# Strip of head 0 loaded and lowered in the norm and projection, with a loop of five on TensorE

## The diff under test

The strip buffer of head 0 lives over both phases. Its load is issued from SyncE's queue behind the other loads of the norm and projection phase, and VectorE lowers it in four operations behind its last projection; in the attention phase, GpSimd neither loads nor lowers it, and waits for strips are counted accordingly. TensorE's seven written-out rounds become a loop of five and two written out. The two phases run under one clean-up. [SW is 2775, STRIP0 1331, KT 121, SPLIT 64.]

```diff
@@ -78,8 +78,17 @@
     return n + NC
 
 
+LOOPED = 5
 BAND_AT = {1: (0,), 2: (1, 2)}
 STEPS_AT = {3: (0, 1, 2, 3), 4: (4, 5, 6, 7), 5: (8, 9, 10, 11), 6: (12, 13, 14, 15)}
+
+
+class FirstStrip:
+
+    def __init__(self, nc, ctx):
+        sb = lambda name, shape: ctx.enter_context(nc.sbuf_tensor(name, shape, DTS["fp32"]))
+        self.strip = sb("strip0", [KT, SW])
+        self.loaded, self.lowered = nc.alloc_semaphore("f_loaded"), nc.alloc_semaphore("f_lowered")
 
 
 def norm_and_project_phase(nc, m):
@@ -150,6 +159,9 @@
             load([(m.w[:, split_at:], m.inputs["w"][:, split_at:]), (m.ident[:, :], m.inputs["ident"]), (m.den_sel[:, :], m.inputs["den_sel"]),
                   (m.head_mask[:, :], m.inputs["head_mask"]), (m.score_b[:, :], m.inputs["score_b"])], s_rest)
 
+            src = bass.AP(m.inputs["line"].tensor, KT - 1, [[GLEN - 1, KT], [1, SW]])
+            sp.dma_start(m.first.strip[:, :], src).then_inc(m.first.loaded, 16)
+
             def store_band(s):
 
                 sp.wait_ge(s_band, s + 1)
@@ -231,7 +243,11 @@
             norm(0)
             spread_deviation(0)
             pe.wait_ge(s_weights, 16)
-            for b in range(B - 1):
+            with hinted_loop(nc, pe, 0, LOOPED) as b:
+                norm(b + 1)
+                project(b)
+                spread_deviation(b + 1)
+            for b in range(LOOPED, B - 1):
                 norm(b + 1)
                 project(b)
                 spread_deviation(b + 1)
@@ -440,6 +456,13 @@
                 for h in STEPS_AT.get(b, ()):
                     step(h)
             project(B - 1)
+            dve.wait_ge(m.first.loaded, 16)
+            edge = STRIP0 + KT
+            for n, (p, w, a, z, side) in enumerate(((0, KT, 0, STRIP0, m.left), (0, SPLIT, STRIP0, SW, m.right), (SPLIT, KT, STRIP0, edge, m.left), (SPLIT, KT, edge, SW, m.right))):
+                part = m.first.strip[p:w, a:z]
+                if n:
+                    dve.wait_ge(m.first.lowered, n)
+                nc.vector.tensor_scalar(part, part, side[p:w, 0:1], None, ALU.subtract).then_inc(m.first.lowered, 1)
 
 
 NU = H * B
@@ -490,7 +513,7 @@
         values = [sb(f"values{j}", [KT, NT, 32], fp32) for j in range(SLOTS)]
         ident3 = sb("ident3", [3 * SUB, SUB], bf16)
         probs = sb("probs", [KT, 2, T], fp32)
-        strip = [sb(f"strip{i}", [KT, SW], fp32) for i in range(2)]
+        strip = [m.first.strip, sb("strip1", [KT, SW], fp32)]
         edges = sb("edges", [KT, 2], fp32)
         tops = [sb(f"tops{i}", [KT, NT, NH], fp32) for i in range(2)]
         shift = sb("shift", [KT, NT], fp32)
@@ -545,7 +568,7 @@
                 nc.gpsimd.tensor_copy(edges[:, 0:1], m.left[0:KT, bass.ds(h, 1)]).then_inc(edges_in, 1)
                 nc.gpsimd.tensor_copy(edges[:, 1:2], m.right[0:KT, bass.ds(h, 1)]).then_inc(edges_in, 1)
                 wait_alone(pool, edges_in, 2 * h + 2, passed["pool"])
-                wait_alone(pool, strip_in[i], pair * (16 * PARTS) + 16 * PARTS, passed["pool"])
+                wait_alone(pool, strip_in[i], pair * (16 * PARTS) + 16 * PARTS * i, passed["pool"])
                 for n, (p, w, a, z, side) in enumerate(((0, KT, 0, STRIP0, 0), (0, SPLIT, STRIP0, SW, 1), (SPLIT, KT, STRIP0, edge, 0), (SPLIT, KT, edge, SW, 1))):
                     part = strip[i][p:w, a:z]
                     if n:
@@ -589,9 +612,6 @@
                     i, b, j = k // B, k % B, k % SLOTS
                     h, u = pair * 2 + i, pair * (2 * B) + k
                     load(u, h, b, j)
-                    if first and k == 0:
-                        take_steps_off(0, h, pair)
-                        pool.wait_ge(strip_ready[0], 4)
                     if not (first and k < 2):
                         split_shift(u - 2, (k - 2) % SLOTS)
                     if not (last and i):
@@ -605,8 +625,7 @@
                             wait_alone(pool, strip_ready[1 - i], (pair + i) * 4 + 4, passed["pool"])
                     pad(u, j)
 
-            for part in range(PARTS):
-                load_strip(0, 0, part)
+            pool.sem_inc(edges_in, 2)
             two_heads(0, first=True)
             with hinted_loop(nc, pool, 1, H // 2 - 1) as pair:
                 two_heads(pair)
@@ -709,7 +728,8 @@
                         dve.wait_ge(turned_ready, u + 2)
                         dve.sem_inc(strip_used, 1)
 
-            dve.wait_ge(strip_ready[0], 4)
+            dve.sem_inc(strip_ready[0], 4)
+            dve.wait_ge(m.first.lowered, 4)
             maximum(0, 0, 0, range(LATE))
             with hinted_loop(nc, dve, 0, H // 2 - 1) as pair:
                 two_heads(pair)
@@ -836,6 +856,15 @@
                 unit(pair * 2 + 2, 0)
             unit(NU - 1, 1)
             copy_result(NU - 1, 1)
+
+
+def encoder_phases(nc, m):
+
+    ctx = ExitStack()
+    with ctx:
+        m.first = FirstStrip(nc, ctx)
+        norm_and_project_phase(nc, m)
+        attention_phase(nc, m)
 
 
 def context_phase(nc, m):
@@ -2080,7 +2109,7 @@
 
 
 
-PHASES = [norm_and_project_phase, attention_phase, context_phase,
+PHASES = [encoder_phases, context_phase,
           target_attention_phases, target_forward_phase, last_attention_phase]
 
 
```

## What the kernel has to compute

```python
n = _ln(ctx, n1_s, n1_b)                         # (8, 1444, 128)
q, k, v = n @ wq.T + bq, n @ wk.T + bk, n @ wv.T + bv   # 16 heads of 8
scores = einsum('bhqd,bhkd->bhqk', q, k) / sqrt(8)
scores = scores + bias[None]                     # bias[h, q, k] depends on k - q alone
out = einsum('bhqk,bhkd->bhqd', softmax(scores), v)
```

## Where the time went without the edit

| | us |
|---|---|
| median of 3 runs | 4749.02 (4748.15 to 4760.29) |
| the profiled execution's own time | 4751.24 |
| its span in the trace | 4749.6 |
| TensorE busy in the span | 4313.1 (91%) |
| VectorE busy | 3543.7 (75%) |
| ScalarE busy | 3013.6 (63%) |
| GpSimd busy | 1347.6 (28%) |

### Profiler output for the unedited kernel

The page is one execution under the profiler, slowest core; times in us unless marked ns, Lnnn a source line. Parts: engine busy times, 40 slices in busy tenths (PEclk is TensorE's granted clock), DMA queues, the critical chain, the costliest instruction groups (busy, mean ns, idle before and its releaser), DMA issues. The chain is left out here.

```text
span 4749.6 us, 186179 instructions
## 1 busy us (share of the span) xinstructions
PE 4313.1 (91%) x70882; PEld 2343.0 (49%) x70882; DVE 3543.7 (75%) x7486; ACT 3013.6 (63%) x5440; POOL 1347.6 (28%) x2290
## 2 busy tenths in 40 slices
PE   5659999999999999999999999999988886799968
PEld 1225555555555555555555555555544434534436
DVE  6658888888898888888888888888852224677522
ACT  2327777777777777777777777777763331134422
POOL 5643232332323323233332323323212123200000
PEclk7769999999999999999999999999999996689978
DMA  5531111111121111112111121111113323101012
GB/s 140 157 87 47 45 44 44 42 48 41 42 51 39 45 44 45 48 37 49 43 47 41 41 51 38 45 45 45 32 58 123 101 82 78 40 25 30 21 42 66
DMA packets 204278, 259.66 MB, mean 55 GB/s; under 512 B 121036, under 2 KB 162428, under 8 KB 203379
## 3 DMA queue, kind: packets, MB, share of 16 engines
q0 software_dynamic: 91136, 145.97, 12.0%
q1 hardware_dynamic: 112370, 102.51, 8.0%
HBM read 183.82 MB, written 61.86 MB: 52 GB/s over the span
## 5 line engine op out<-in xcount | busy, mean ns | idle before, releaser
L679 DVE CUSTOM_DVE_ANT_0 a_ps<-a_ps,strip 121x722 f32<-121x722 f32 (+1 forms) x3072 | 2747.0, 931 | 383.3 <-PE a_ps L730 267.9
L819 ACT ACTIVATE probs<-b_ps 121x482 f32<-121x482 f32 (+3 forms) x4608 | 2471.5, 571 | 718.1 <-PE b_ps L748 404.5
L745 PE MATMUL b_ps<-queries,keys 111*32 111x482 bf16 (+3 forms) x18432 | 1808.5, 368 | 65.3 <-PE o_ps L759 39.1
L730 PE MATMUL a_ps<-keys,queries 108*32 108x361 bf16 (+1 forms) x24576 | 1551.2, 322 | 57.8 <-DMA v_in<-d_v 30.0
L759 PE MATMUL o_ps<-probs,values 121*32 121x361 f32 x12288 | 1227.3, 467 | 2.3 <-issue 1.9
L730 PEld LDWEIGHTS a_ps<-keys,queries 108*32 108x32 bf16 (+1 forms) x24576 | 582.5, 96 | 655.2 <-DVE tops L679 384.9
L745 PEld LDWEIGHTS b_ps<-queries,keys 111*32 111x32 bf16 (+1 forms) x18432 | 548.8, 96 | 523.6 <-ACT probs L819 306.9
L748 PE MATMUL b_ps<-band,ident 96*32 96x284 bf16 (+40 forms) x8704 | 653.4, 246 | 0.2 <-issue 0.2
L562 POOL DMA_DIRECT2D queries<-d_qp x384 | 223.7, 583 | 1264.0 <-PEq L789 1218.9
L759 PEld LDWEIGHTS o_ps<-probs,values 121*32 121x32 f32 x12288 | 378.0, 111 | 175.5 <-issue 3.5
L679 DVE DVE_READ_ACCUMULATOR2_ANT tops<- 121x1 f32 (+1 forms) x3072 | 432.2, 141 | 0.0
(11 more groups left out here) (266 smaller groups left out, 3257.2 us busy)
## 6 DMA issues: line engine op xcount, KB each, us to landing
band<-d_band POOLq DMA_DIRECT2D x128, 213.0 KB, 3.1
queries<-d_qp POOLq DMA_DIRECT2D x384, 67.7 KB, 2.6
keys<-d_kp POOLq DMA_DIRECT2D x384, 67.7 KB, 2.8
strip<-in_line POOLq DMA_DIRECT2D x48, 328.0 KB, 3.8
keys<-d_step POOLq DMA_DIRECT2D x128, 101.5 KB, 3.3
d_att<-result SPq DMA_DIRECT2D x512, 11.3 KB
d_vc<-c_vc SPq DMA_DIRECT2D x24, 257.1 KB
x_vals<-d_vc SPq DMA_DIRECT2D x8, 771.4 KB
```

What stands on the lines that cost most here:

```text
L679: nc.vector.tensor_tensor_reduce(out=block_ps, in0=block_ps, in1=strip[i][0:rows, x0:x0 + HALF].rearrange("p (c x) -> p c x", c=2), scale= ...
L730: last = nc.tensor.matmul(a_ps[p:p + w, 2 * half + c, 0:KC], queries[j][0:A_ROWS, KT * t + p:KT * t + p + w], keys[j][0:A_ROWS, HALF * hal ...
L745: last = nc.tensor.matmul(b_ps[p:p + w, c, 0:QL[c]], keys[j][0:ROWS, KT * t + p:KT * t + p + w], queries[j][0:ROWS, QS[c]:QS[c] + QL[c]], ...
L819: nc.scalar.activation(probs[0:rows, t % 2, QS[c]:QS[c] + QL[c]], b_ps[0:rows, c, 0:QL[c]], ACT.Exp).then_inc(exp_out, 1)
```

## Timing with the edit

The edit saved 1.0% of the run time.

The changed kernel takes 4702.47 us (median of 4 runs, 4698.11 to 4708.11) against 4748.59 us for the kernel before beside it: 46.1 us less, a ratio of 0.990 with a 95% interval of 0.9879 to 0.9921.

What follows compares the result with a forecast made beforehand. The prediction took a serial start as the bound: VectorE's first attention maximum waits for GpSimd to lower the strip. Start 13 + clean-up 1 - GpSimd 1 - loop 2 = 11 us gained, 4738 us, between 4727 and 4748.

Steps and rivals of the forecast that it cites:

- the steady attention is untouched: Attention after its start: the steady part, some 31 us a unit, was claimed not to change.
- register work: TensorE's new loop in the norm phase: back edge hidden in idle time, 0.4 us a round, 2 us lost in all.
- The strongest way to the other side: New TensorE loop's back edge costs 3 us a round, GpSimd held up 5.2 us: 6 us slower, 4755 us.
- Lowering and loading out of the way: Attention start: without GpSimd's strip transfers and lowering, VectorE's first maximum comes 13.0 us earlier, near 278.0.
- The joint clean-up: Between the two phases: one clearing of semaphores and one barrier go, an estimated gain of 1 us.
- VectorE's new work: VectorE behind its last projection: 4,219 columns of subtraction take 5.2 us, done before the last store is issued.
- 1 us for GpSimd: End of the norm and projection phase: GpSimd, feeding the last stores, is slowed by VectorE's lowering, 1 us lost.
- A gain of over 0.3%: Whole kernel: over 14.2 us faster, needing nearly all terms on the good side; chance 0.32.
- no clear change: Whole kernel: time within 0.3% of the kernel before; chance 0.63.

Runs made afterwards that it cites:

- the loop at place 100: The changed kernel with TensorE's attention loop begun at place 100 of a block of 256 instructions: 4842.89 us, ratio 1.0212.

## Looking back

### Why the prediction was wrong

The forecast was 4738 us, 11 us less than before, and 4702.47 us came out, 46.1 us less.

**The step that failed is the sentence that the steady attention is untouched.** The sum counted only what happens before the attention starts and put the steady attention at nothing, since no operation in it changes. But of the 51 us by which the spans differ the trace shows 38.7 us in the steady attention, from the first unit's finished row maxima to the last's. The main cause of the measured gain is the place of TensorE's code. Making seven written-out rounds into a loop took 453 instructions away ahead of the attention's own loop. The 4,262 instructions of its body are fetched anew each round, in blocks of 256. Moved so, the last fetch before the loop goes back to its head starts 2.84 us ahead of the round's last matmul instead of 1.81 us, and the gap at its back edge fell from 1.14 to 0.28 us in the mean, at 30 back edges. With nothing of the change in it, 59 idle instructions that put the attention loop at the same place in a block took the kernel before from 4745.27 to 4723.09 us, and its steady stretch from 3189 to 3156 us. Putting the changed kernel's loop back to its old place with 197 such instructions took the stretch from 3150 to 3185 us. The loop of five alone gave 31 us, the strip and the clean-up alone 7 us by the medians and 14 us by the spans, with the stretch at 3189 us. The 0.86 us saved at each back edge make 26 of the 38.7 us; how the rest comes with the placement, and which instruction starts the fetch, stays open. (The steady attention was also put at some 31 us a unit; 3189 us between 128 shifts are 25.1 us. The sum didn't use it.)

**The back edge.** The forecast looked at the back edge of the new, short loop in the norm phase, took it for hidden, and allowed 2 us for register work. The first half was right and the second cost nothing: with the loop alone, the first maximum started 1.0 us earlier. What it did not ask is what shorter code does to the loops behind it. The strongest way to the other side that it named, a back edge that costs 3 us a round, does exist, but in the attention's loop: with the head placed 20 instructions further than in a good place, the gap was 3.39 us a round and the kernel took 4842.89 us. That the forecast named 3 us for a back edge is luck: it meant another loop.

**The start.** Lowering and loading out of the way was put at 13 us; from the phase's first operation to VectorE's first maximum it fell from 24.20 us (266.80 to 291.00) to 11.50 us (263.94 to 275.44), 12.7 us. From the issue of its first load to its first matmul, TensorE was given 8.2 us and took 7.8 us (266.62 to 274.45). The joint clean-up was put at 1 us: from the last store's issue to the phase's first operation it took 7.83 us before and 6.42 us after, so 1.4 us.

**VectorE's new work.** 5.2 us were forecast for the lowering, and it took 5.3 us (248.40 to 253.74), off the path. The total agrees in part by luck: the forecast used one rate for all columns, but the operation over 1,331 columns took 0.92 us, the one over 1,444 took 1.69, the one over 121 took 0.99 and the one over 1,323 took 1.64 us. Three of GpSimd's operations beside it took 1.7 us instead of 1.1 us, 1.9 us in all against the 1 us allowed. Even so the phase's last store went out 1.45 us earlier than before, where the forecast had allowed 1 us for GpSimd and 2 us for the loop in the other direction. So the start gained 15.6 us by the first maximum (291.00 to 275.44) against 11 us in the sum.

**What it comes to.** For the strip and the clean-up alone 7 us were measured by the medians and 11 us by the ratio (5 to 17), so the 11 us of the sum, which also holds 2 us against the loop, would have been a fair forecast of that part. The range of 4727 to 4748 us was too narrow because it held no term for moved code. A gain of over 0.3% had a chance of 0.32, less than no clear change had; 1.0% came out, for a reason that was in none of the terms.

The Trainium skill, "Runtime: NRT & Kernel Launch", section "Instruction fetch mechanics", says that code is fetched in blocks of 16 KiB, that a branch taken to a target outside the window held costs a fetch, and that crossing a block boundary is mostly hidden. The trace agrees with the first two: 17 packets of 16 KB for a round of 4,262 instructions, and at least 2.69 us from the start of the last packet to the head's first matmul. Here, though, this fetch starts 1.8 to 2.8 us ahead of the round's last matmul in all kernels but the one with the loop at place 100, so that only part of it, or nothing, is left to wait for. With the third the trace agrees where the loop is left: the gap there is 0.27 us.

### What to carry to other kernels

A large loop whose code is fetched again each round has a place in its fetch blocks, and any edit ahead of it on the same engine moves it. Before crediting an edit with a gain, or dropping it for a loss, compare a stretch that it shouldn't touch, and repeat it with the loop kept in place or with idle instructions added. Two places of the hot loop's head were worth 131 us here, and the strip itself 7 to 15, so it is worth measuring two or three. A fixed place is not better by itself: with the head fixed at place 80 the kernel took 4711.59 us, and at the place where the edit had happened to leave it 4702.47 us.

### What was unexpected of the hardware

- Twenty instructions of offset of one loop's head changed a kernel of 4.7 ms by 131 us (4711.59 against 4842.89 us).
- From the start of the last 16 KB packet of code to the first matmul of the loop's head, never less than 2.69 us passed in any of eight traces, though the packet's own transfer took only about 1 to 1.3 us of it (969 and 1294 ns for two of before).
- Gaps of 3.4 us on TensorE cost the steady attention about one and a half times their extra length, 146 us for 93 us. Behind 28 of 30 such gaps the granted clock fell to half for 3.4 or 6.8 us, and that made another 37 us; behind gaps of 1.1 us it did not fall.
- 197 additions to a semaphore on TensorE took long enough to move the barrier behind them by 12 us, although TensorE had been idle there for 16 us (from 247.7 to the next phase's first operation at 263.9 us).
